# One decoder layer on eight cores: new instruction orders around the two norms and the cross-attention softmax

## The chip, the cores and the metric

The kernel runs on all 8 cores of one Trainium2 chip, each core on its own 512 of the 4096 tokens, with no exchange between cores. A core has five engines with instruction streams of their own: TensorE (PE; its weight loads are PEld), VectorE (DVE), ScalarE (ACT), GpSimd (POOL) and SyncE (SP), which here only issues transfers. They meet through semaphores. The metric is the device time in microseconds of the slowest core; lower is better.

## The reference, cut to what matters

```python
x = layernorm(x + attn(x))              # retention with xpos rotation, decay, group norm, gate, W_O
x = layernorm(x + xattn(x, ctx, ctx))   # 32 heads of 8 in 8 groups: softmax(q k / sqrt(8)) v, Wfc, bfc
x = layernorm(x + ffn(x))               # w1, w2 made ternary by their mean size; exact gelu; b1, b2

def absmean_quant(w):
    scale = jnp.mean(jnp.abs(w))
    mask = (jnp.abs(w) >= scale * 0.7).astype(w.dtype)
    return jnp.sign(w) * mask
```

`x` and `ctx` are (64, 64, 256) float32, the feed-forward part has 1024 hidden columns.

## The kernel before

A core's 512 tokens are two blocks `n` of 256 (four sequences of 64), and a block is two tiles `t` of 128 tokens. Both blocks go through the stages: query and key products, rotation, retention scores and values (`ret_values`, L368), group norm, gate and `ret_out`; first layer norm; cross attention; second norm; feed-forward (`feed_forward`, L549, in four quarters `u` of 256 hidden columns, then `hidden_out`, L567); third norm; store. Every engine's stream is a straight list of calls, written out by hand at the end of its section: that list alone sets the order on the engine, and an engine that reaches a wait holds everything behind it. No planner and no loop decides anything.

The steps that this text follows, with the names in the kernel:

- **Layer norm `k` of block `n`**: `norm_sum`, `norm_stats`, `norm_moments`, `norm_eps` on VectorE (two tiles each, semaphores `a`, `st`, `ag`, `ep`), `norm_rstd` on GpSimd (a power of -0.5, L1177), `norm_apply` (L976 on VectorE, L1183 on GpSimd). Then TensorE transposes the tile (`x1_transposes`, `x2_transposes`), ScalarE copies it to a rounded high part (`high_part`, T_hi, L638) and VectorE subtracts to get the low part (`low_part`, T_lo, L876). Products take high and low parts in turn, for precision.
- **Softmax of block `n`, tile `t`, half `half`** (32 heads in two halves): scores of a tile on TensorE (`cross_scores`, L462, into the PSUM tensor `big`); maximum and shift of each half on VectorE (`softmax_max` L985, `softmax_shift` L993); eight transposes of a half on TensorE (`prob_transposes`, L484, into PSUM `pair0`); exponential on ScalarE (`exponent`, L770); the product with the values, which also sums the weights (`prob_values`, L506); `weight_inverses` and `normalize` on VectorE; `mixed_transposes` on TensorE, `mixed_out` on ScalarE, `cross_out` (L528) on TensorE. The scores of the next tile wait until the shift has read `big`, and the transposes of a half wait until the exponential before has read `pair0`. So the eight halves of a core go one after the other.
- **Ternary weights**: `weight_sizes` and `weight_means` give the thresholds; `first_masks` (VectorE) and `first_ternary` (GpSimd) make `w1q`; `second_signs` (ScalarE: a sign pass L719 and a size pass L722 over 128x2048), `second_mask` (VectorE) and `second_ternary` (GpSimd) make `w2q`.
- **Cross keys**: `ctx_keys` (TensorE) gives the keys of a block in `big`, and `cross_keys` (ScalarE, L738) copies them four times, each with a mask column of `small`.
- **Fillers**: `keep_warm` (L285) issues matmuls of 512 columns on zeros whose results nobody reads.

The list of TensorE around the second block's cross attention reads

```python
            prob_transposes(1, 1, 0)
            x2_transposes(0)
            feed_forward(0, 0)
            feed_forward(0, 1)
            prob_transposes(1, 1, 1)
```

Of the kernel before, what the change touches and what calls it, by code (L numbers as in the profile page):

```python
# [31 lines left out]
TP = TB // P  # L32
# [60 lines left out]
def build(nc, x, xt, ct, wqk, wvg, wo, gnw, gnb, xwq, xwkv, xwfc, xbfc, w1, b1, w2, b2,  # L93
# [5 lines left out]
    with stack:  # L99
# [12 lines left out]
        def sem(name):  # L112
# [93 lines left out]
            kx_ps kx_sb vx_ps vx_sb vd vbd  # L206
# [9 lines left out]
        def tile_done(eng, step, n, t):  # L216

            eng.wait_ge(S[step], TP * n + t + 1)
# [53 lines left out]
        def _(eng):  # L272
# [160 lines left out]
            def x1_transposes(n):  # L433
                landed(eng, "ident_in")
                tile_done(eng, "a1", n, n)
                keep_warm(norm1_bank[n], 2)
                transposes(x1[n], norm1_bank[n], "x1T", n, "x1d")

            def cross_queries(n):
                if n == 0:  # L440
                    tile_done(eng, "a1", n, 1)
                    keep_warm(query_bank[n], 1)
                done(eng, "x1Tl", n)
                eng.wait_ge(S["w_late"], 1)
                project(WXQ, T_hi[n], T_lo[n], query_bank[n], "xq")

            def cross_scores(n, t):

                if t == 1:
                    part_done(eng, "xd", n, 1)  # L450
                elif n == 1:
                    part_done(eng, "xd", 0, 3)
                else:
                    done(eng, "kx_sb", 1)
                    done(eng, "vx_sb", 0)
                    done(eng, "w_thr", 0)
                done(eng, "qx", n)
                for c in range(KC):
                    for b in range(2):
                        for r in range(4):  # L460
                            rows, tok = slice(32 * r, 32 * r + 32), (BS // TP * t + b) * SEQ
                            mm = eng.matmul(big[b * SEQ:(b + 1) * SEQ, r, c, :], qx[n][rows, c, tok:tok + SEQ],  # L462
                                            kx[n][rows, c, 2 * t + b, :, :].rearrange("p j s -> p (j s)"),
                                            start=True, stop=True)
                mm.then_inc(S["xs"], 1)

            def prob_transposes(n, t, half):

                if half == 1:
                    part_done(eng, "xp", n, 2 * t)  # L470
                elif t == 1:
                    part_done(eng, "xp", n, 1)
                elif n == 1:
                    part_done(eng, "xp", 0, 3)
                else:
                    done(eng, "vbd", 0)
                if half == 0:
                    keep_warm(banks[0][0], 2)
# [75 lines left out]
            def hidden_out(n):  # L554

                eng.wait_ge(S["w_quant2"], 1)
                if n == 0:
                    part_done(eng, "h", n, 2)
                quarters, tiles, parts = range(FC // 2), range(TP), (h_hi, h_lo)
# [31 lines left out]
            ctx_keys(1)  # L591
            x1_transposes(0)
            ctx_values()
            weight_means()
# [13 lines left out]
            cross_scores(1, 0)  # L608
            prob_values(0, 1)
            prob_transposes(1, 0, 0)  # L610
            mixed_transposes(0, 1)
            cross_out(0)
            cross_scores(1, 1)
            prob_transposes(1, 0, 1)
# [5 lines left out]
            prob_transposes(1, 1, 1)  # L620
            mixed_transposes(1, 0)
            feed_forward(0, 2)
            prob_values(1, 1)
            feed_forward(0, 3)
            mixed_transposes(1, 1)
            cross_out(1)
            hidden_out(0)
            x2_transposes(1)
            feed_forward(1, 0)
# [6 lines left out]
        def _(eng):  # L636
# [79 lines left out]
            def second_signs():  # L716

                landed(eng, "w2_in")
                eng.activation(w2q[:, :, :].rearrange("p a b -> p (a b)"), w2_raw, ACT.Sign).then_inc(S["w_sign"], 1)  # L719
                eng.wait_ge(S["w_abs"], 2)  # L720
                done(eng, "w_sign", 0)
                eng.activation(w2_raw, w2_raw, ACT.Abs).then_inc(S["w_size"], 1)  # L722
# [11 lines left out]
            def cross_keys(n):  # L734

                done(eng, "kx_ps", n)
                for j in range(XJ):
# [88 lines left out]
            cross_values_spread()  # L826
            second_signs()
            exponent(0, 0, 0)
            exponent(0, 0, 1)
            high_part("x1T", 1)  # L830
            exponent(0, 1, 0)
            cross_queries(1)
            exponent(0, 1, 1)
            mixed_out(0, 0)
            exponent(1, 0, 0)
            mixed_out(0, 1)
            exponent(1, 0, 1)
            exponent(1, 1, 0)
            high_part("x2T", 0)
            exponent(1, 1, 1)  # L840
            eng.preload_act_table_set("gelu_and_others")
            mixed_out(1, 0)
# [18 lines left out]
        def _(eng):  # L861
# [72 lines left out]
            def normed(n):  # L934
# [7 lines left out]
                eng.tensor_tensor(y_g[n][:, :, :], y_g[n][:, :, :], gate[n][:, :, :], ALU.add).then_inc(S["z"], 1)  # L942

# [132 lines left out]
            norm_apply(0, 1, 1)  # L1076
            low_part("x1T", 0)
# [5 lines left out]
            softmax_max(0, 0, 1)  # L1083
            softmax_shift(0, 0, 1)
# [7 lines left out]
            norm_eps(1, 1, 1)  # L1092
            softmax_max(0, 1, 0)
            softmax_shift(0, 1, 0)
            softmax_max(0, 1, 1)
            low_part("x1T", 1)
# [3 lines left out]
            second_mask()  # L1100
            softmax_max(1, 0, 0)
            softmax_shift(1, 0, 0)
            weight_inverses(0, 1)
            normalize(0, 1)
            softmax_max(1, 0, 1)
            softmax_shift(1, 0, 1)
# [8 lines left out]
            softmax_max(1, 1, 0)  # L1115
            softmax_shift(1, 1, 0)
            softmax_max(1, 1, 1)
            low_part("x2T", 0)
            softmax_shift(1, 1, 1)
            weight_inverses(1, 0)  # L1120
            normalize(1, 0)
            weight_inverses(1, 1)
# [42 lines left out]
        def _(eng):  # L1165
# [12 lines left out]

            def norm_apply(n, k, t):

                y = (x1, x2, y_out)[k - 1][n]
                tile_done(eng, f"po{k}", n, t)
                eng.tensor_scalar(y[:, t, :], y[:, t, :], bn2[:, n, k - 1, t, 0:1], rstd[:, n, k - 1, t:t + 1],  # L1183
                                  ALU.subtract, ALU.mult).then_inc(S[("x1d", "x2d", "y3d")[k - 1]], 1)
# [70 lines left out]
            norm_apply(1, 1, 0)  # L1255
            norm_apply(1, 1, 1)
# [4 lines left out]
            norm_apply(0, 2, 0)  # L1261
            norm_apply(0, 2, 1)
# [59 lines left out]
```

## Time and profile before

| what | value |
|---|---|
| time, median of 3 runs | 118.99 us (117.87 to 121.86) |
| the profiled execution: time, and span of its slowest core (core 7) | 119.95 us, 118.2 us |
| spans of the eight cores in it | 114.2 to 118.2 us |
| busy on core 7: PE, PEld, DVE, ACT, POOL | 91.1, 79.3, 76.3, 54.8, 42.4 us |
| mean granted TensorE clock, core 7 and core 0 | 0.921, 0.966 |
| chain that ended last, shares | PE 56%, ACT 21%, issue 7%, DVE 7%, DMA 4% |

The profiled execution is 0.8% above the median. TensorE is the busiest engine, but no engine is full: the chain of waits goes back and forth between engines. The clock column is the share of full TensorE speed that was granted: 1.0 is 2.4 GHz and 0.5 is 1.2 GHz. A start is counted from the first instruction of the core, and the time of a row with a count (x8) runs from the first start to the last end.

### The profile page before, as it was taken

What the parts mean: (1) busy time and instruction counts of PE and PEld (TensorE: products, weight loads), DVE (VectorE), ACT (ScalarE), POOL (GpSimd) and SP (SyncE); (2) the same over time, 40 slices, a digit from 0 to 9 for tenths busy, and PEclk for the clock granted to TensorE, in tenths of its full rate; (3) what the DMA queues carried; (4) which work ended last, traced back from release to release, by engine and by line L of the source; (5) the groups of instructions that cost most, each with busy time, mean ns of one, the idle gap of its engine ahead of it and who ended that gap; (6) DMA issues with size and microseconds to landing.
All of it is one profiled execution on the core that took longest, in us unless ns stands there. A gap on an engine that the chain in (4) does not pass through costs nothing.

```text
span 118.2 us, 2902 instructions; the slowest of 8 cores (114.2 to 118.2 us)
## 1 busy us (share of the span) xinstructions
PE 91.1 (77%) x1219; PEld 79.3 (67%) x1219; DVE 76.3 (65%) x139; ACT 54.8 (46%) x92; POOL 42.4 (36%) x53
## 2 busy tenths in 40 slices
PE   0079989658969996965799998779779958969920
PEld 0079979546658895744596976548679847959910
DVE  4229979999954739999601959497080116487962
ACT  4242276974839777496302542230502996028200
POOL 8600450800400440775910086047000088942021
PEclk9999999999999999998555999999558999999997
DMA  2898999892000000000000000000000000000022
GB/s 50 224 260 268 268 356 314 252 278 74 6 0 6 6 0 0 6 0 0 0 6 0 0 0 6 0 0 6 0 0 0 6 0 0 0 3 0 6 89 89
DMA packets 7181, 7.61 MB, mean 64 GB/s; under 512 B 1536, under 2 KB 6272, under 8 KB 7168
## 3 DMA queue, kind: packets, MB, share of 16 engines
q1 hardware_dynamic: 6752, 7.02, 20.0%
q10 hardware_dynamic: 416, 0.39, 1.0%
q8 instruction: 10, 0.16, 0.6%
q14 instruction: 3, 0.02, 0.1%
HBM read 6.89 MB, written 0.52 MB: 63 GB/s over the span
## 4 chain that ended last, share of the span: by engine, by line
PE 56%; ACT 21%; issue 7%; DVE 7%; DMA 4%; POOL 2%; POOLq 0%; DVEq 0%; ACTq 0%
PE pair L484 7%; PE big L302 7%; PE pair L506 6%; PE big L549 6%; PE pair L567 5%; ACT heads_b L770 4%; DMA heads_a<-in_wqk 4%; PE pair L368 4%; PE pair L302 4%; PE pair L285 3%; ACT q_par L784 3%; PE big L462 3%; ACT w_hi L638 2%; ACT v_kx L738 2%; PE pair L383 2%
## 5 line engine op out<-in xcount | busy, mean ns | idle before, releaser
L770 ACT ACTIVATE heads_b<-pair 128x1024 f32<-128x1024 f32 x8 | 8.2, 1026 | 21.2 <-PE pair L484 21.2
L1177 POOL TENSOR_TENSOR rstd<-rstd,minus_half 128x1 f32<-128x1 f32 x12 | 6.6, 563 | 23.5 <-DVE rstd L969 23.5
L484 PE MATMUL pair<-ident,heads_a 128*128 128x128 f32 x64 | 10.5, 319 | 1.3 <-ACT heads_b L770 1.3
L506 PEld LDWEIGHTS pair<-vx_bd,heads_b 128*64 128x64 f32 x256 | 9.3, 160 | 3.1 <-ACT heads_b L770 2.9
L484 PEld LDWEIGHTS pair<-ident,heads_a 128*128 128x128 f32 x64 | 9.0, 166 | 3.3 <-ACT heads_b L770 1.7
L506 PE MATMUL pair<-vx_bd,heads_b 128*64 128x18 f32 x256 | 9.8, 227 | 1.6 <-ACT heads_b L770 1.6
L985 DVE TENSOR_REDUCE e_max<-big 128x16 f32<-128x1024 f32 x8 | 9.7, 1217 | 1.4 <-PE big L462 1.4
L876 DVE TENSOR_TENSOR T_lo<-pair,T_hi 128x512 fp32r<-128x512 f32 x4 | 2.8, 692 | 11.9 <-ACT T_hi L638 11.9
L1217 POOL TENSOR_TENSOR w_lo<-q_par,w_hi 128x512 fp32r<-128x512 f32 x4 | 5.1, 1276 | 13.6 <-ACT w_hi L638 13.4
L993 DVE TENSOR_TENSOR heads_a<-big,e_max 128x1024 f32<-128x1024 f32 x8 | 9.8, 1222 | 0.2
L549 PE MATMUL big<-T_hi,w1q 128*128 128x256 f32 x32 | 7.6, 323 | 2.2 <-DVE T_lo L876 1.5
L368 PE MATMUL pair<-heads_a,v_kx 128*32 128x64 f32 x256 | 5.0, 221 | 4.0 <-issue 3.4
L285 PE MATMUL pair<-zeros 128*128 128x512 bf16 x21 | 7.9, 441 | 0.0
L784 ACT ACTIVATE q_par<-big,b_sb 128x256 f32<-128x256 f32 x16 | 6.7, 471 | 2.5 <-PE big L549 1.9
L1202 POOL TENSOR_TENSOR w2q<-w2q,w_ge 128x512 fp32r<-128x512 f32 x4 | 4.5, 1158 | 8.8 <-DVE w_ge L1024 8.8
L549 PEld LDWEIGHTS big<-T_hi,w1q 128*128 128x128 f32 x32 | 5.7, 220 | 2.8 <-DVE T_lo L876 1.9
L302 PE MATMUL big<-T_hi,w_hi 128*128 128x256 f32 x8 | 2.4, 401 | 6.7 <-ACT w_hi L638 6.7
L368 PEld LDWEIGHTS pair<-heads_a,v_kx 128*32 128x32 f32 x256 | 4.1, 110 | 5.2 <-issue 4.3
L638 ACT ACTIVATE T_hi<-pair 128x512 fp32r<-128x512 f32 x4 | 2.4, 597 | 11.0 <-PE pair L279 11.0
L549 PE MATMUL big<-T_lo,w1q 128*128 128x256 f32 x32 | 7.2, 310 | 0.2 <-DVE T_lo L876 0.2
L567 PE MATMUL pair<-w2q,w_hi 128*128 128x256 f32 x32 | 6.1, 292 | 0.7 <-POOL w_lo L1217 0.7
L302 PEld LDWEIGHTS big<-T_hi,w_hi 128*128 128x128 f32 x8 | 2.0, 308 | 6.7 <-issue 6.7
(137 smaller groups left out, 245.4 us busy)
## 6 DMA issues: line engine op xcount, KB each, us to landing
w_raw<-in_w SPq DMA_DIRECT2D x2, 1024.0 KB, 12.7
xT_in<-in_xt SPq DMA_DIRECT2D x2, 256.0 KB, 5.5
decay<-in_c_decay SPq DMA_DIRECT2D x1, 512.0 KB, 9.0
cT_in<-in_ct SPq DMA_DIRECT2D x2, 256.0 KB, 7.4
x_in<-in_x SPq DMA_DIRECT2D x2, 256.0 KB, 8.6
out<-x_b SPq DMA_DIRECT2D x3, 128.0 KB, 1.7
heads_a<-in_wqk ACTq DMA_DIRECT2D x1, 256.0 KB, 5.2
heads_a<-in_wqk SPq DMA_DIRECT2D x1, 256.0 KB, 6.8
```

Of the source, the lines that this page charges most:

```text
L285: eng.matmul(bank.rearrange("p a b -> p (a b)"), zeros[:, 0:P], zeros[:, :], start=True, stop=True)
L302: mm = eng.matmul(o[:, oc, :], a[:, w, kc, cols], b[:, kc, :], start=(u == 0 and kc == 0), stop=(u == 2 and kc == KC - 1))
L368: mm = eng.matmul(banks[n][1][32 * r:32 * r + 32, c, t * P + b * SEQ:t * P + (b + 1) * SEQ], v_par[n][:, par, b, t, c * P + 32 * r:c * P + ...
L484: mm = eng.transpose(banks[0][r][:, q // 2, q % 2 * P:(q % 2 + 1) * P], flat[:, at:at + P], ident[:, :])
L506: mm = eng.matmul(pv_heads[n][t][b * SEQ:(b + 1) * SEQ, head:head + 2, :] .rearrange("p h e -> p (h e)"), pT[n][:, r, c, jj, b * SEQ:(b + ...
L549: mm = eng.matmul(big[:, u, oc, :], w1q[:, kc, fc * P:(fc + 1) * P], a[n][:, kc, :], start=(a is T_hi and kc == 0), stop=(a is T_lo and kc ...
L567: mm = eng.matmul(banks[n][t][:, 0, :], a[:, fc, t * P:(t + 1) * P], w2q[:, fc, :], start=(fc == 0 and a is h_hi), stop=(fc == FC - 1 and ...
L770: eng.activation(pT[n][:, 2 * half:2 * half + 2, :, :, :].rearrange("p r a b c -> p (r a b c)"), pairs[0][:, :, :, :].rearrange("p r a b - ...
L784: mm = eng.activation(h_sb[n][:, u % 2, oc, :], big[:, u, oc, :], ACT.Gelu, bias=b1_sb[:, fc:fc + 1])
L985: eng.tensor_reduce(e_max[n][:, heads], score_rows(half), AX.X, ALU.max).then_inc(S["xm"], 1)
L993: eng.tensor_tensor(e_sb[n][:, heads, :], score_rows(half), bcast(e_max[n][:, heads], 2, SEQ), ALU.subtract).then_inc(S["xd"], 1)
L1177: eng.tensor_tensor(r, r, minus_half[:, 0:1], ALU.pow).then_inc(S[f"po{k}"], 1)
```

## The change

All five lists but SyncE's are rewritten, and a few waits and fillers with them:

- On TensorE `ctx_keys(0)` goes between `ret_values(1, 0)` and `ret_values(1, 1)`; `x1_transposes(1)` moves ahead of the second half's scores; `cross_queries(1)` goes ahead of `prob_values(0, 0)`; the last exponentials' transposes go ahead of the feed-forward quarters; `prob_values(1, 1)` and `cross_out(1)` go between the quarters; `x2_transposes(1)` goes into the middle of `hidden_out(0)`. Fillers are fewer on most places, and more ahead of `x1_transposes(1)` (4) and of the second scores (3).
- On ScalarE the first exponential goes ahead of the sign and size passes, two of the eight key passes go, and the table load for gelu now stands ahead of `high_part("x2T", 0)`.
- On VectorE the first norm of block 1 (`norm_sum` to `norm_eps`) goes between the two halves of the first softmax tile, `norm_apply` of (1, norm 1) and (0, norm 2) come over from GpSimd, and two key passes (`first_keys`) come over from ScalarE. The softmax passes of block 1 go ahead of the second norm of block 0.
- GpSimd loses the four `norm_apply` calls.

```diff
             ret_values(1, 0)
+            ctx_keys(0)
             ret_values(1, 1)
-            ctx_keys(0)
             ret_out(0)
...
             prob_transposes(0, 0, 0)
+            x1_transposes(1)
             cross_scores(0, 1)
             prob_transposes(0, 0, 1)
+            cross_queries(1)
             prob_values(0, 0)
-            x1_transposes(1)
             prob_transposes(0, 1, 0)
-            cross_queries(1)
+            cross_scores(1, 0)
             prob_transposes(0, 1, 1)
...
             prob_values(1, 0)
-            prob_transposes(1, 1, 0)
+            prob_transposes(1, 1, 1)
             x2_transposes(0)
+            mixed_transposes(1, 0)
             feed_forward(0, 0)
+            prob_values(1, 1)
             feed_forward(0, 1)
...
+            cross_out(1)
             feed_forward(0, 3)
...
+            hidden_out(0, (0,))
             x2_transposes(1)
+            hidden_out(0, (1,))
...
-                for j in range(XJ):
+                for j in range(2 * n, XJ):
...
+            def first_keys():
+
+                done(eng, "kx_ps", 1)
+                for j in range(2):
+                    mm = eng.tensor_scalar(kx[1][:, :, :, j, :], big[:, 1, :, :].rearrange("p c (s t) -> p c s t", t=SEQ),
+                                           small[:, j:j + 1], None, ALU.mult)
+                mm.then_inc(S["kx_first"], 1)
```

ScalarE around the first exponential (`heads_b0` is the first block's exponentials, `T_hi1` the high part of block 1's first norm). Before:

```order
L719 ACTIVATE w2q<-w2_raw 128x2048
L722 ACTIVATE w2_raw<-w2_raw 128x2048
L770 ACTIVATE heads_b0<-pair0 128x1024 x2
L638 ACTIVATE T_hi1<-pair1 128x512
L770 ACTIVATE heads_b0<-pair0 128x1024
```

In the change:

```order
L774 ACTIVATE heads_b0<-pair0 128x1024
L719 ACTIVATE w2q<-w2_raw 128x2048
L638 ACTIVATE T_hi1<-pair1 128x512
L724 ACTIVATE w2_raw<-w2_raw 128x2048
L774 ACTIVATE heads_b0<-pair0 128x1024
```

One exponential now stands ahead of both passes and one behind them, with T_hi1 in between.

VectorE from the first maximum on (`x11` is block 1 of the first norm). Before:

```order
L985 TENSOR_REDUCE e_max0<-big 128x16
L993 TENSOR_TENSOR heads_a0<-big,e_max0 128x1024
L985 TENSOR_REDUCE e_max0<-big 128x16
L993 TENSOR_TENSOR heads_a0<-big,e_max0 128x1024
L957 TENSOR_TENSOR x11<-pair1,x_in1 128x256 x2
L961 BN_STATS bn6<-x11 128x6 x2
```

In the change:

```order
L998 TENSOR_REDUCE e_max0<-big 128x16
L1006 TENSOR_TENSOR heads_a0<-big,e_max0 128x1024
L970 TENSOR_TENSOR x11<-pair1,x_in1 128x256 x2
L974 BN_STATS bn6<-x11 128x6 x2
L978 BN_AGGR bn2<-bn6 128x2 x2
L982 TENSOR_SCALAR rstd<-bn2 128x1 x2
L998 TENSOR_REDUCE e_max0<-big 128x16
L989 TENSOR_SCALAR x11<-x11,bn2,rstd 128x256 x2
L1006 TENSOR_TENSOR heads_a0<-big,e_max0 128x1024
L881 TENSOR_TENSOR T_lo1<-pair1,T_hi1 128x512
```

The norm and its two applies now stand between the first half's shift and the second half's.

ScalarE at the end of the cross attention (`T_hi0` is now the high part of block 0's second norm). Before:

```order
L770 ACTIVATE heads_b1<-pair0 128x1024 x2
L638 ACTIVATE T_hi0<-pair1 128x512
L770 ACTIVATE heads_b1<-pair0 128x1024
L841 ACT_TABLE_LOAD
L638 ACTIVATE gate_w1<-pair1 128x256
```

In the change:

```order
L774 ACTIVATE heads_b1<-pair0 128x1024 x2
L845 ACT_TABLE_LOAD
L638 ACTIVATE T_hi0<-pair1 128x512
L638 ACTIVATE gate_w1<-pair1 128x256
L788 ACTIVATE q_par0<-big,b1_sb 128x256 x2
```

The last exponential and the table load now stand ahead of T_hi0, on which the first feed-forward quarter waits.

## Rows read from the trace of the kernel before

**Rows 1.** Spans and clocks of the cores, the slowest.
```profile
core 7: 118.2 us, clock 0.921
```

**Rows 2.** Two stretches of core 7: length, PE busy and count, clock, DMA.
```profile
55.00:65.30 10.30, 9.37 (x86) 0.50 0.01 2
...
82.40:89.20 6.80, 5.33 (x26) 0.50 0.00 0
```

**Rows 3.** Timeline of core 7, ScalarE: start, duration (us), line, operation, idle before.
```profile
43.37 2.42 ACT L738 ACTIVATE v_kx<-big,small 128x512 f32<-128x512 f32 x4
...
50.22 1.91 ACT L719 ACTIVATE w2q<-w_raw 128x2048 fp32r<-128x2048 f32 x1
...
54.16 1.03 ACT L770 ACTIVATE heads_b<-pair 128x1024 f32<-128x1024 f32 x1
...
91.75 1.28 ACT L841 ACT_TABLE_LOAD   x1
93.05 0.39 ACT L638 ACTIVATE gate_w<-pair 128x256 f32<-128x256 f32 x1
...
97.80 0.83 ACT L784 ACTIVATE q_par<-big,b_sb 128x256 f32<-128x256 f32 x2
...
98.66 0.64 ACT L638 ACTIVATE w_hi<-q_par 128x512 fp32r<-128x512 f32 x1
```

**Rows 4.** Timeline of core 7, VectorE.
```profile
47.91 1.22 DVE L985 TENSOR_REDUCE e_max<-big 128x16 f32<-128x1024 f32 x1
...
52.70 0.74 DVE L957 TENSOR_TENSOR x<-pair,x_in 128x256 f32<-128x256 f32 x2
...
54.43 1.22 DVE L985 TENSOR_REDUCE e_max<-big 128x16 f32<-128x1024 f32 x1
...
111.44 0.73 DVE L976 TENSOR_SCALAR x_b<-x_b,bn,rstd 128x256 f32<-128x256 f32 x2
```

**Rows 5.** Timeline of core 7, TensorE.
```profile
34.44 0.63 PE L368 MATMUL pair<-heads_a,v_kx 128*32 128x64 f32 x26 [1.11 <-issue]
...
58.32 3.61 PE L506 MATMUL pair<-vx_bd,heads_b 128*64 128x18 f32 x64 [0.69 <-ACT heads_b L770]
...
69.72 2.05 PE L506 MATMUL pair<-vx_bd,heads_b 128*64 128x18 f32 x64
...
74.69 1.97 PE L528 MATMUL pair<-wfc_sb,gate_w 128*128 128x256 f32 x8 [1.26 <-ACT gate_w L638]
76.58 1.12 PE L462 MATMUL big<-v_kx,gate 32*64 32x256 f32 x32
...
77.63 1.09 PE L484 MATMUL pair<-ident,heads_a 128*128 128x128 f32 x8
```

**Rows 6.** Chain of work that ended last, core 7: start, duration, engine, line.
```profile
65.89 1.43 PE pair L302 x12
...
71.77 0.54 PE pair L285 x2
...
86.37 3.43 PE big L549 x16
...
105.21 3.86 PE big L549 x30
```

**Rows 7.** Timeline of core 7, GpSimd.
```profile
97.97 2.68 POOL L1217 TENSOR_TENSOR w_lo<-q_par,w_hi 128x512 fp32r<-128x512 f32 x2 [0.40 <-ACT w_hi L638]
...
100.60 1.09 POOL L1177 TENSOR_TENSOR rstd<-rstd,minus_half 128x1 f32<-128x1 f32 x2
```

**Rows 8.** Timeline of core 1, ScalarE: first and third exponential.
```profile
54.86 1.02 ACT L770 ACTIVATE heads_b<-pair 128x1024 f32<-128x1024 f32 x1
...
62.50 1.03 ACT L770 ACTIVATE heads_b<-pair 128x1024 f32<-128x1024 f32 x1 [0.71 <-PE pair L484]
```

**Rows 9.** Timeline of core 0, ScalarE: third exponential.
```profile
63.87 1.03 ACT L770 ACTIVATE heads_b<-pair 128x1024 f32<-128x1024 f32 x1 [1.75 <-PE pair L484]
```

**Rows 10.** Timeline of core 0, VectorE: T_lo of block 0, second norm.
```profile
82.82 0.69 DVE L876 TENSOR_TENSOR T_lo<-pair,T_hi 128x512 fp32r<-128x512 f32 x1 [2.85 <-ACT T_hi L638]
```

More of the change, by code:

```diff
@@ L454, in cross_scores @@
                     done(eng, "kx_sb", 1)
+                    done(eng, "kx_first", 0)
                     done(eng, "vx_sb", 0)
@@ L552, in feed_forward, with hidden_out @@
                 mm.then_inc(S["f"], 1)
-            def hidden_out(n):
+            def hidden_out(n, tiles=range(TP)):
                 eng.wait_ge(S["w_quant2"], 1)
-                if n == 0:
-                    part_done(eng, "h", n, 2)
-                quarters, tiles, parts = range(FC // 2), range(TP), (h_hi, h_lo)
+                quarters, parts = range(FC // 2), (h_hi, h_lo)
                 for u, t, a in ([(u, t, a) for t in tiles for u in quarters for a in parts] if n == 0 else
@@ L599, in _ @@
             prob_transposes(0, 0, 0)
+            x1_transposes(1)
             cross_scores(0, 1)
             prob_transposes(0, 0, 1)
+            cross_queries(1)
             prob_values(0, 0)
-            x1_transposes(1)
             prob_transposes(0, 1, 0)
-            cross_queries(1)
+            cross_scores(1, 0)
             prob_transposes(0, 1, 1)
             mixed_transposes(0, 0)
-            cross_scores(1, 0)
             prob_values(0, 1)
             prob_transposes(1, 0, 0)
+            cross_scores(1, 1)
+            prob_transposes(1, 0, 1)
             mixed_transposes(0, 1)
             cross_out(0)
-            cross_scores(1, 1)
-            prob_transposes(1, 0, 1)
+            prob_transposes(1, 1, 0)
             prob_values(1, 0)
-            prob_transposes(1, 1, 0)
+            prob_transposes(1, 1, 1)
             x2_transposes(0)
+            mixed_transposes(1, 0)
             feed_forward(0, 0)
+            prob_values(1, 1)
             feed_forward(0, 1)
-            prob_transposes(1, 1, 1)
-            mixed_transposes(1, 0)
+            mixed_transposes(1, 1)
             feed_forward(0, 2)
-            prob_values(1, 1)
+            cross_out(1)
             feed_forward(0, 3)
-            mixed_transposes(1, 1)
-            cross_out(1)
-            hidden_out(0)
+            hidden_out(0, (0,))
             x2_transposes(1)
+            hidden_out(0, (1,))
             feed_forward(1, 0)
@@ L736, in cross_keys @@
                 done(eng, "kx_ps", n)
-                for j in range(XJ):
+                if n == 1:
+                    done(eng, "kx_first", 0)
+                for j in range(2 * n, XJ):
                     mm = eng.activation(kx[n][:, :, :, j, :],
@@ L826, in _ @@
             cross_values_spread()
+            exponent(0, 0, 0)
             second_signs()
[L828 removed]
+            high_part("x1T", 1)
+            second_sizes()
             exponent(0, 0, 1)
[L830 removed]
+            cross_queries(1)
             exponent(0, 1, 0)
[L832 removed]
             exponent(0, 1, 1)
@@ L1092, in _ @@
             norm_eps(1, 1, 1)
+            softmax_max(0, 0, 1)
+            norm_apply(1, 1, 0)
+            norm_apply(1, 1, 1)
+            softmax_shift(0, 0, 1)
+            low_part("x1T", 1)
             softmax_max(0, 1, 0)
@@ L1099, in _ @@
             normalize(0, 0)
-            second_mask()
             softmax_max(1, 0, 0)
             softmax_shift(1, 0, 0)
+            softmax_max(1, 0, 1)
+            softmax_shift(1, 0, 1)
             weight_inverses(0, 1)
             normalize(0, 1)
-            softmax_max(1, 0, 1)
-            softmax_shift(1, 0, 1)
+            second_mask()
+            softmax_max(1, 1, 0)
+            softmax_shift(1, 1, 0)
+            softmax_max(1, 1, 1)
+            softmax_shift(1, 1, 1)
             norm_sum(0, 2, 0)
```

42 lines of the change are left out of this document (15 added, 27 removed).

## The prediction

> **What bounds the kernel now.** I read the spans first: the time is that of the slowest core, core 7 [rows 1]. Then the clock by stretch: on this core TensorE ran at 0.50, the 1.2 GHz level, for 10.30 us from 55 and for 6.80 us from 82.4 [rows 2]. Last the timelines around these two stretches, to tell what the change can save by order from what it can save by clock. No engine is full; one half of the softmax after the other walks from VectorE to TensorE to ScalarE and back.
>
> The price of half rate is best seen by comparing cores at full clock there. From the first exponential to the third, core 1 took 62.50 - 54.86 = 7.64 us [rows 8]. From the third exponential to the end of block 0's second T_lo, core 0 took 83.51 - 63.87 = 19.64 us [rows 9, 10]. Core 7's first exponential started at 54.16 [rows 3], so at full clock that T_lo would have ended at 54.16 + 7.64 + 19.64 = 81.4; its feed-forward started at 86.37 [rows 6], 4.9 us later. The first two feed-forward quarters took 3.43 us for 16 matmuls; at the later pace of 30 in 3.86 they are 2.06 [rows 6], another 1.4. So core 7 without half rate would be 118.2 - 6.3 = **111.9 us** long, and I first lay the changed order out against that, all at full clock.
>
> **The change, part by part.**
>
> *Key products between the value bursts.* The second burst of `ret_values` waited 1.11 us for its instructions [rows 5]. With 12 matmuls in front of it, that wait is covered. But the engines behind are not waiting for TensorE alone there, so I count it with the next edit.
>
> *Two key passes to VectorE.* ScalarE's four took 2.42 us [rows 3], so it gains up to 1.2. VectorE has no such pass in this trace; the bounds are 0.35 us (half of the nearest row) and 0.69 each, that row being T_lo of the same width out of PSUM [rows 10]. I take 0.65, as the width is the same. They stand in VectorE's own queue ahead of the masks and the first maximum, at 47.91 [rows 4]. The gain there is between 0 and 1.2; I take the middle, 0.6: first maximum at 47.3.
>
> *The norm inside the first softmax tile, the first exponential ahead of the weight passes.* The first exponential moves up by the two weight passes, 1.91 us each [rows 3], less what else limits it. But nothing follows from it alone: the second tile's scores need the shift of the second half, and that is now behind the norm. Along VectorE: maximum and shift of one half 2 x 1.22, the norm 54.43 - 52.70 = 1.73, a maximum 1.22, two applies 0.73, a shift 1.22 [rows 4]: 47.3 + 7.3 = 54.6. Then scores 1.12, transposes 1.09 [rows 5]; in TensorE's queue the query product 1.43, a filler 0.27, values 2.05, two fillers 0.54, transposes 1.09 [rows 5, 6]. Neighbouring TensorE blocks overlap by about 0.07 (76.58 + 1.12 against 77.63 [rows 5]), over six joints 0.4. The third exponential starts at 61.8, where the order before at full clock has it too (54.16 + 7.64). **Term: 0.0.** What disappears is the emptiness of TensorE there: block 1's transposes, a query product and seven fillers now fill the place ahead of the first half-rate stretch. I take that stretch as gone.
>
> *Cross attention up to T_lo of block 0.* The chain of the remaining halves: six exponentials 6 x 1.03, five sets of transposes 5 x 1.09, two value products 2 x 2.05, three fillers 3 x 0.27, one half copy 0.39, `cross_out` 1.97, and now, ahead of T_hi, the last exponential's table load of 1.28; then T_hi 0.64 and T_lo 0.69 [rows 3, 5, 6, 10]. Sum 21.5, less four joints, 21.2 against 19.64. **Term: +1.6.** Here the change collects all of the softmax before the feed-forward, which used to start with one half open. GpSimd's lost applies save nothing here: the second norm is done while the halves still run.
>
> At the load I weighed a rule. The row after the load starts at 93.05, 0.02 us behind its end [rows 3], so I count 1.28 us. The Trainium skill, "ScalarE: Activation LUTs", section "What ACT_TABLE_LOAD costs", adds a drain of about 1.38 us to each switch of sets; by that rule this term would be +3.0 and the time 120.5 us. The trace shows no such pause on the side of the load where it would now be felt.
>
> *Feed-forward of block 0, until GpSimd's last low part.* Before: 86.37 to 100.65, 14.3 us [rows 6, 7], less 1.4 for half rate, 12.9. Now: two quarters 2.06, filler and values 2.3, gelu 0.86 and copy 0.64, half copy 0.39, `cross_out` 1.97, a quarter 1.03, gelu and copy 1.5, low part 1.34 [rows 3, 5, 6, 7]: 12.1. **Term: -0.8.** The early softmax pays back less than it cost, because `cross_out(1)` now stands ahead of the last quarter.
>
> *From there to block 1's T_lo.* Before 100.65 to 105.21, 4.6 us. Now the two powers 1.09 are still behind the low part on GpSimd [rows 7]; then an apply 0.37, two transposes 0.27, the second tile of `hidden_out` (16 matmuls at 0.129, 2.06), which now stands behind those transposes, a sum 0.37, T_lo 0.69, and six hand-overs of 0.02 to 0.05: 5.0 [rows 4 to 6, 10]. **Term: +0.4.** The last 13.0 us are untouched.
>
> Sum at full clock: 111.9 + 0.0 + 1.6 - 0.8 + 0.4 = **113.1 us**: the order itself is 1.2 us longer.
>
> *The clock.* The half-rate stretch from 82.4 came after values, waits and transposes with little between. The changed order has such a place again: values, a wait of about 1.1 for the exponential, transposes, and then exponential, load, T_hi and T_lo, 1.03 + 1.28 + 0.64 + 0.69 = 3.6 us in which TensorE has only the transposes of the second norm and of one tile of mixed heads, and no filler. So I expect one half-rate stretch on every core, now over dense work. Priced by rows: values 3.61 against 2.05, +1.6 [rows 5]; two quarters +1.4 [rows 6]; for the last transposes and `cross_out`, no row at half rate, between nothing and a doubling, +3.1; I take half, 1.5. Sum 4.5: 117.6 on core 7. Core 1's first exponential is 0.7 later than core 7's [rows 3, 8], so the slowest core comes to 118.3.
>
> Against the profiled execution (span 118.2, time 119.95, 0.8% above the median) that is a time of 120.05, and in terms of the median **119.1 us: no change**. About 2% is what a measurement of this kernel tells from none.
>
> **The rivals.**
> 1. *The clock stays up, faster.* If the new gap costs only the two quarters (+1.4), the slowest core is 113.1 + 0.7 + 1.4 = 115.2: 116.0 us in terms of the median; with no half rate at all 114.6. For it: the change fills the first empty place, and the quarters that follow the second are dense. Against: the new gap has no filler, and core 7's record shows values counting for little there: half rate began right after a value product.
> 2. *Half rate lasts, slower.* From the point at which the stretch outlasts `prob_values(1, 1)`, the rest of the now dense feed-forward runs in it: two value products +3.1, four quarters +2.7, `cross_out` +2.0: 7.8 instead of 4.5, so 121.6 and 122.5 us by the median. For it: the 10.30 us stretch of core 7 [rows 2] lasted through a value product; with eight cores one is likely to have the worst place. Against: the quarters ended the stretch from 82.4 [rows 2, 6].
> 3. *An edit doesn't do what it says*: the 1.11 us for instructions stay and nothing behind hides them, or VectorE's key passes cost all that ScalarE gains (0.6). Then 119.7 to 120.8 us. No row speaks for it.
>
> **Numbers.** Forecast 0.50, rival 1 0.25, rival 2 0.19, rival 3 0.06. The likeliest time is 119.1 us. The range runs from between rival 1's two times, 115.4, to rival 2's 122.5; the start's bounds of 0.6 lie within. Faster by over 2% (under 116.6) is rival 1 without its upper edge, 0.23; slower (over 121.4) is rival 2 with a little of rival 3, 0.21; within 2% 0.56.
>
> **What will show it.** Right: no half rate from 55 to 65 on most cores; the second exponential no earlier than 56.5, though the first starts near 51; the third near 61.8; T_hi of block 0 directly behind the load, and TensorE idle for about 3 us ahead of the first quarter; one half-rate stretch around 78 to 90; the last low part followed by both powers and only then by block 1's second-norm transposes. Wrong: full clock in that gap, or a chain of halves clearly shorter than 21 us.

## The result and the profile after

The changed kernel takes **124.17 us** (median of 4 runs, 123.83 to 126.73) against 119.40 us for the kernel before on the same chip: ratio **1.0475**, 95% interval 1.035 to 1.060. It is slower; the forecast was 119.1 us, no change, with 122.5 as the upper end. Every kernel is compared with the kernel before on the same chip, where that took 119.4 to 121.0 us. Executions fall into a fast and a slow state, ratios with an interval compare fast ones alone, and since those of e1 and e3 to e7 rest on too few of them for a verdict at 2%, and e8, e10 and e11 have none, these experiments are read by their links below. Of the profiled execution (124.14 us) these are the spans of core 0, of the second latest and the latest core, and of core 7, which set the time before [rows 1]:

```profile
core 0: 117.9 us, clock 0.937
core 1: 120.6 us, clock 0.923
...
core 4: 121.8 us, clock 0.910
...
core 7: 117.4 us, clock 0.921
```

Core 7 came out close to where it was put (117.6), but by luck: it started its first maximum 1.4 us ahead of the forecast (45.95 against 47.3), which made up for what follows, and it is now the earliest of eight. The windows of core 7 (length, PE busy and count, clock, DMA), beside [rows 2]:

```profile
55.00:65.30 10.30, 9.55 (x186) 1.00 0.01 3
81.90:92.10 10.20, 10.10 (x92) 0.50 0.00 0
98.90:102.30 3.40, 3.13 (x14) 0.50 0.00 0
```

The stretch at 55 is at full clock, as forecast. From 82 on TensorE is at 0.50, the 1.2 GHz level, for three times the 3.4 us that most cores of before had there, and busy throughout. All eight cores have this stretch (10.24 us long, from 81.9 to 86.4 on), and seven a second of 3.41 us some 17 us after the start of the first. ScalarE's and VectorE's timelines of core 7 show the order as forecast, link by link:

```profile
49.92 1.02 ACT L774 ACTIVATE heads_b<-pair 128x1024 f32<-128x1024 f32 x1 [1.75 <-PE pair L485]
...
55.47 1.03 ACT L774 ACTIVATE heads_b<-pair 128x1024 f32<-128x1024 f32 x1 [0.44 <-PE pair L485]
...
60.51 1.02 ACT L774 ACTIVATE heads_b<-pair 128x1024 f32<-128x1024 f32 x1 [3.02 <-PE pair L485]
...
78.28 1.02 ACT L774 ACTIVATE heads_b<-pair 128x1024 f32<-128x1024 f32 x1 [1.18 <-PE pair L485]
79.33 1.28 ACT L845 ACT_TABLE_LOAD   x1
80.62 0.60 ACT L638 ACTIVATE T_hi<-pair 128x512 fp32r<-128x512 f32 x1
81.25 0.69 DVE L881 TENSOR_TENSOR T_lo<-pair,T_hi 128x512 fp32r<-128x512 f32 x1 [3.77 <-ACT T_hi L638]
```

T_hi starts 0.01 us behind the load's end (79.33 + 1.28 = 80.61). The drain of about 1.38 us that the Trainium skill, "ScalarE: Activation LUTs", section "What ACT_TABLE_LOAD costs", adds to a switch of sets is not there: the load also starts only 0.03 us behind the exponential (78.28 + 1.02 = 79.30). TensorE of core 7 then, from the last work ahead of the feed-forward:

```profile
78.52 0.38 PE L518 MATMUL pair<-ident,o_q 128*128 128x128 f32 x2
82.00 0.79 PE L550 MATMUL big<-T_hi,w1q 128*128 128x256 f32 x2 [3.10 <-DVE T_lo L881]
...
84.45 3.61 PE L507 MATMUL pair<-vx_bd,heads_b 128*64 128x18 f32 x64
87.99 0.80 PE L550 MATMUL big<-T_hi,w1q 128*128 128x256 f32 x2
...
92.08 1.97 PE L529 MATMUL pair<-wfc_sb,gate_w 128*128 128x256 f32 x8
...
97.99 0.50 PE L566 MATMUL pair<-w2q,w_hi 128*128 128x256 f32 x2 [1.55 <-POOL w_lo L1228]
```

TensorE is empty for 3.10 us, and from the first matmul behind that on it has half rate: the first three quarters and the value product (3.61, full rate 2.05 [rows 5]) run in it, `cross_out` (1.97 [rows 5]) no longer. The second empty place, 1.55 us in `hidden_out` waiting for GpSimd, stands ahead of the second stretch.

For everything that follows I cut each core's run at four rows: start of the first maximum, start of the third exponential, end of block 0's second-norm T_lo, end of block 1's. The table has the medians over the eight cores of one profiled execution per kernel (us; since they are medians, a row need not add up to a span). "Third exp" is counted from the first maximum.

| kernel | first max at | to third exp | to T_lo(0) | to T_lo(1) | to the end |
|---|---|---|---|---|---|
| forecast, core 7, full clock | 47.3 | 14.5 | 21.2 | 17.1 | 13.0 |
| before | 48.1 | 16.3 | 20.1 | 19.1 | 13.0 |
| after | 47.3 | 14.6 | 21.4 | 22.5 | 13.0 |
| e1 filled gap | 47.2 | 14.6 | 21.4 | 19.0 | 13.0 |
| e2 both gaps filled | 46.9 | 14.6 | 21.4 | 17.8 | 13.0 |
| e3 first part | 46.2 | 14.6 | 19.3 | 18.2 | 13.3 |
| e4 second part | 47.4 | 15.6 | 24.2 | 21.3 | 13.3 |
| e5 before, filled | 48.0 | 13.9 | 20.0 | 17.6 | 13.0 |
| e6 load behind T_hi | 46.8 | 14.6 | 20.0 | 17.8 | 13.0 |
| e7 cross_out last | 46.2 | 14.6 | 21.4 | 16.1 | 13.0 |
| e8 first part, filled | 46.6 | 14.6 | 19.3 | 17.6 | 13.3 |
| e9 both moves, filled | 46.8 | 15.0 | 20.4 | 16.1 | 13.0 |
| e10 values later | 47.3 | 14.6 | 21.4 | 22.1 | 13.0 |
| e11 both moves, no filler | 47.3 | 14.6 | 20.2 | 16.0 | 13.0 |
| e12 T_lo first | 47.9 | 14.6 | 20.0 | 14.5 | 13.5 |

### The profile page after: what moved, and what is told of

It reads as the page before. It is cut to its first block, busy times and chain, and to the rows that moved or that the text cites. A ratio compares the mean times of both kernels' runs of the same rounds, so it can differ in the third digit from the quotient of the medians.

```text
span 121.8 us, 2894 instructions; the slowest of 8 cores (117.4 to 121.8 us)
## 1 busy us (share of the span) xinstructions
PE 93.5 (77%) x1210; PEld 81.8 (67%) x1219; DVE 79.6 (65%) x145; ACT 53.4 (44%) x90; POOL 37.8 (31%) x49
## 4 chain that ended last, share of the span: by engine, by line
PE 51%; DVE 15%; ACT 10%; issue 9%; POOL 9%; DMA 3%; POOLq 0%; DVEq 0%; ACTq 0%
PE pair L507 8%; PE big L550 8%; PE pair L485 6%; PE big L302 6%; PE pair L566 5%; ACT heads_b L774 4%; PE pair L368 4%; PE pair L302 4%; POOL w1q L1203 4%; DMA xT_in<-in_xt 3%; POOL rstd L1195 3%; PE big L463 3%; PE pair L289 2%; POOL w_lo L1228 2%; PE pair L529 2%
## 5 line engine op out<-in xcount | busy, mean ns | idle before, releaser
L788 ACT ACTIVATE q_par<-big,b_sb 128x256 f32<-128x256 f32 x16 | 6.7, 471 | 13.9 <-PE big L550 12.9
L550 PE MATMUL big<-T_hi,w1q 128*128 128x256 f32 x32 | 8.5, 353 | 3.1 <-DVE T_lo L881 3.1
L1228 POOL TENSOR_TENSOR w_lo<-q_par,w_hi 128x512 fp32r<-128x512 f32 x4 | 5.1, 1273 | 17.1 <-ACT w_hi L638 17.1
L485 PE MATMUL pair<-ident,heads_a 128*128 128x128 f32 x64 | 9.2, 290 | 1.5 <-ACT heads_b L774 1.2
L485 PEld LDWEIGHTS pair<-ident,heads_a 128*128 128x128 f32 x64 | 7.7, 148 | 3.6 <-ACT heads_b L774 2.6
L1213 POOL TENSOR_TENSOR w2q<-w2q,w_ge 128x512 fp32r<-128x512 f32 x4 | 4.5, 1157 | 14.9 <-DVE w_ge L1037 14.9
L550 PEld LDWEIGHTS big<-T_hi,w1q 128*128 128x128 f32 x32 | 6.3, 240 | 3.4 <-DVE T_lo L881 3.3
L550 PE MATMUL big<-T_lo,w1q 128*128 128x256 f32 x32 | 7.9, 335 | 0.9 <-DVE T_lo L881 0.9
L566 PE MATMUL pair<-w2q,w_hi 128*128 128x256 f32 x32 | 6.6, 313 | 1.6 <-POOL w_lo L1228 1.6
L550 PEld LDWEIGHTS big<-T_lo,w1q 128*128 128x128 f32 x32 | 6.3, 242 | 1.1 <-DVE T_lo L881 1.1
L566 PEld LDWEIGHTS pair<-w2q,w_hi 128*128 128x128 f32 x32 | 5.4, 217 | 1.8 <-POOL w_lo L1228 1.8
L1012 DVE RECIPROCAL o_rec<-pair 128x32 f32<-128x32 f32 x4 | 1.4, 353 | 7.4 <-PE pair L507 7.4
L566 PE MATMUL pair<-w2q,w_lo 128*128 128x256 f32 x32 | 6.2, 299 | 0.0
```

Source lines behind the costliest of these rows:

```text
L550: mm = eng.matmul(big[:, u, oc, :], w1q[:, kc, fc * P:(fc + 1) * P], a[n][:, kc, :], start=(a is T_hi and kc == 0), stop=(a is T_lo and kc ...
L566: mm = eng.matmul(banks[n][t][:, 0, :], a[:, fc, t * P:(t + 1) * P], w2q[:, fc, :], start=(fc == 0 and a is h_hi), stop=(fc == FC - 1 and ...
L788: mm = eng.activation(h_sb[n][:, u % 2, oc, :], big[:, u, oc, :], ACT.Gelu, bias=b1_sb[:, fc:fc + 1])
L1228: eng.tensor_tensor(h_lo[:, part, :], h_sb[0][:, u % 2, :, :], h_hi[:, part, :], ALU.subtract)\
```

## The experiments

My theory after the result: the loss is TensorE's clock, dropped by the empty place that the new order makes ahead of the feed-forward. The rival: the new order is itself longer than I summed, and the clock goes along with it. Line numbers of the experiments lie a few above those of after.

**e1 and e2: fill the empty places.**

```
             mixed_transposes(1, 0)
+            keep_warm(big[:, 0, :, :], 12)
             feed_forward(0, 0)
...
             prob_values(1, 0)
+            keep_warm(big[:, 0, :, :], 4)
             prob_transposes(1, 1, 1)
```

> The changed kernel with twelve filler matmuls (bf16 zeros into a free bank) in TensorE's queue between the mixed-head transposes and the first feed-forward quarter of block 0, and four more ahead of the last probability transposes, where TensorE stands empty for 3.1 and 1.2 us. Nothing else moves. Theory (the loss is clock: the empty place drops TensorE to half rate for 10.24 us over the feed-forward): full rate from 82 on, T_lo of block 0 to T_lo of block 1 shrinks from 22.5 us by about 4, and the time falls from 124.2 to about 120. Rival (the order itself is longer, the clock is a bystander): the section stays within 1 us of 22.5 and the time stays between 123.3 and 125. A third outcome, that fillers run but half rate comes nonetheless, would leave the time at 124 to 125 with half rate in the trace.

e2 adds `keep_warm(banks[0][1], 6)` ahead of the last `hidden_out` quarter of the first tile and 4 ahead of `x2_transposes(1)`.

> As the run before, and besides six fillers ahead of the last hidden products of the first tile of block 0 and four ahead of the second-norm transposes of block 1, where TensorE waits 1.6 us for GpSimd's last low part. Theory: the half-rate stretch of 3.41 us near 99 goes too, another 1.2 us or so: about 118.8, close to the kernel before. Rival (order): 123.3 to 125. If the second stretch sits in the shade of the wait for GpSimd's powers, the time equals that of the run before within 0.4.

Measured: e1 118.98 us, ratio 0.986 (0.979 to 0.993); e2 119.27 us, ratio 0.989 (0.981 to 0.997). TensorE of core 3 in e2, the timeline and two windows:

```profile
78.89 2.75 PE L285 MATMUL big<-zeros 128*128 128x512 bf16 x12
82.14 0.50 PE L552 MATMUL big<-T_hi,w1q 128*128 128x256 f32 x2 [0.51 <-DVE T_lo L887]
```
```profile
82.10:92.30 10.20, 9.30 (x114) 1.00 0.01 2
97.00:100.40 3.40, 2.52 (x21) 1.00 0.00 0
```

The fillers fit into the wait, the feed-forward starts no later (0.05 us behind the end of T_lo), and from there to the tail full clock holds on all eight cores in e2; in e1 five still have the second stretch. T_lo to T_lo falls by 3.5 us in e1 and another 1.2 in e2 (22.46 to 17.83): the clock's price on a median core is **4.6 us**. The rival's share is smaller: at full clock the three links from the first maximum to T_lo(1) take 53.8 us, 1.0 more than I had summed. The whole time of e2 is no better than that of e1: in its slowest core (117.2 us) the first maximum started at 48.9 and half rate came near 69, which no filler of e2 touches.

**e3 and e4: each part of the change alone.** e3 has after's orders up to `prob_transposes(0, 1, 0)` and before's from there; e4 the reverse (`norm_apply` of the part that goes back stands on GpSimd again).

```
 e3, TensorE                         e4, TensorE
 x1_transposes(1)                    cross_scores(0, 1)
 cross_scores(0, 1)                  prob_transposes(0, 0, 1)
 ...                                 ...
 prob_transposes(0, 1, 1)            cross_scores(1, 0)
 mixed_transposes(0, 0)              prob_transposes(0, 1, 1)
 cross_scores(1, 0)                  mixed_transposes(0, 0)
 ... (as before)                     ... (as after)
```

> The first part of the change alone: key products between the value bursts, two key passes on VectorE, the first exponential ahead of the weight passes, the second norm inside the first softmax tile; from the mixed-head transposes of block 0's first tile on, every engine runs in the order of before. Theory: the half-rate stretch from 55 to 65 is gone on all cores and that at 82 to 86 of before stays; the slowest core falls from 118.2 to between 114.5 and 117, the time to 116 to 118.5, faster than before by about 2 us. Rival (the first part itself does harm: it delays some cores' start by up to 3 us and brings half rate at 67 to 71): 120 to 122.5.

> The second part of the change alone: start and first two softmax tiles in the order of before, and from the scores of block 1 on the changed order (all of the softmax ahead of the feed-forward, table load ahead of T_hi, norm applies on VectorE, cross_out of block 1 between the quarters, the split hidden products). Theory: the stretch from 55 to 65 stays as before and the one of 10.24 us over the feed-forward comes on top: slower than before by 3 to 7 us, 122.5 to 127. Rival (the harm is in the first part): within 1.5 us of before, 118 to 121.

Measured: e3 116.08 us, ratio **0.964** (0.950 to 0.978); e4 127.39 us, ratio **1.057** (1.044 to 1.070). The two parts work against each other. Windows of core 5 and core 1 in e3, then of core 4 in e4:

```profile
55.00:65.30 10.30, 9.18 (x166) 1.00 0.01 2
80.10:90.30 10.20, 8.96 (x115) 1.00 0.01 2
```
```profile
81.90:85.30 3.40, 3.40 (x18) 0.50 0.00 0
```
```profile
55.40:65.60 10.20, 8.59 (x84) 0.50 0.01 2
86.10:99.70 13.60, 10.75 (x97) 0.50 0.00 1
```

In e3 the stretch at 55 is gone on all cores and the later one is 3.41 us on four of them, absent on four. In e4 the stretch at 55 to 61 stands on five cores (seven in before), the later one on all, 6.8 to 13.7 us long; the time is 0.4 us above what was expected. So the first part removes half rate and the second makes more of it than there was.

**e5: before, with fillers alone**, to see whether the first part's gain is clock or order. There are ten, two of them ahead of the first value product, which the cut leaves out.

```
+                    if n == 0:
+                        keep_warm(big[:, 0, :, :], 3)
                     part_done(eng, "xd", n, 1)
...
+                    if n == 0 and t == 0:
+                        tile_done(eng, "a1", 1, 1)
+                        keep_warm(banks[1][0], 5)
                     part_done(eng, "xp", n, 2 * t)
```

> The kernel before in its own order, with eleven more filler matmuls in the place where its first half-rate stretch begins: three ahead of the scores of block 0's second tile, five ahead of the second probability transposes, two more ahead of the first value product. What it tells apart: where the gain of the first part alone (ratio 0.964) comes from. If it is the clock from 55 to 65, fillers alone bring most of it: ratio 0.965 to 0.985, and no half rate from 55 to 65. If it is the 1.4 us of the start and the reorder, the fillers bring under 1 us: ratio 0.99 to 1.01.

Measured: 117.32 us, ratio 0.969 (0.946 to 0.993). Windows of core 3 at the two places of [rows 2]:

```profile
55.00:65.30 10.30, 9.64 (x118) 1.00 0.01 2
82.40:89.20 6.80, 6.56 (x100) 1.00 0.01 2
```

Fillers in the old order give nearly what the first part gave. First maximum to third exponential is 13.9 us here and 14.6 in e3: at full clock the first part's order is 0.7 us *longer* in this link, and gives as much back in the next (19.3 in e3 against 20.0). Its gain is clock, and the earlier start. e5 is also the measured full-clock run of the old order, which the forecast had to work out: five of its cores have full clock from 34 us to the tail.

**e6 and e7: two links of the second part**, each against e2; e6 has seven fillers in the shorter wait instead of twelve.

```
 e6:  exponent(1, 1, 1)                       e7:  feed_forward(0, 2)
     +high_part("x2T", 0)                         -cross_out(1)
      eng.preload_act_table_set(...)               feed_forward(0, 3)
     -high_part("x2T", 0)                         +cross_out(1)
```

> The changed kernel with fillers at both places, and the table load behind block 0's second-norm T_hi again instead of ahead of it (seven fillers in the shorter gap instead of twelve). Theory (the order of the second part costs about 2 us against the first part alone, and the load ahead of T_hi is 1.28 us of it): T_lo of block 0 ends 1.3 us earlier against the third exponential (20.1 us instead of 21.4) and the time falls by 1.3, ratio 0.975 to 0.981. Rival (what sets block 0's feed-forward is the last value product and cross_out of block 1, or the load now delays the first gelu): the time moves by less than 0.5, ratio 0.985 to 0.993.

> The changed kernel with fillers at both places, and cross_out of block 1 behind the last feed-forward quarter of block 0 instead of ahead of it. The forecast said that cross_out ahead of that quarter eats what the early softmax pays back. Theory: gelu and GpSimd's low part of that quarter come some 2.5 us earlier, cross_out ends 1.0 us later, the powers of block 1's second norm are held by cross_out alone and end about 1.2 us earlier: from T_lo of block 0 to T_lo of block 1 16.6 us instead of 17.8, ratio about 0.979. Rival (the powers come out no earlier, since cross_out moved back by as much as the queue gained): 17.5 to 18.2 us, ratio 0.986 to 0.993.

Measured: e6 117.22 us, ratio 0.977 (0.951 to 1.002); e7 115.64 us, ratio 0.967 (0.940 to 0.995). The intervals are wide, the links are not: third exponential to T_lo falls from 21.4 to 20.0 in e6, T_lo to T_lo from 17.8 to 16.1 in e7, the other links stay. ScalarE of core 0 in e6, then TensorE and GpSimd of core 3 in e7, and GpSimd of core 3 in e2:

```profile
78.19 1.02 ACT L780 ACTIVATE heads_b<-pair 128x1024 f32<-128x1024 f32 x1 [1.18 <-PE pair L485]
79.12 0.59 ACT L644 ACTIVATE T_hi<-pair 128x512 fp32r<-128x512 f32 x1
79.72 1.28 ACT L852 ACT_TABLE_LOAD   x1
```
```profile
88.80 1.97 PE L529 MATMUL pair<-wfc_sb,gate_w 128*128 128x256 f32 x8
```
```profile
90.12 2.67 POOL L1234 TENSOR_TENSOR w_lo<-q_par,w_hi 128x512 fp32r<-128x512 f32 x2 [0.39 <-ACT w_hi L644]
92.75 1.07 POOL L1201 TENSOR_TENSOR rstd<-rstd,minus_half 128x1 f32<-128x1 f32 x2
```
```profile
94.55 1.07 POOL L1201 TENSOR_TENSOR rstd<-rstd,minus_half 128x1 f32<-128x1 f32 x2
```

In e6 T_hi no longer pays for the load, which runs beside T_lo. In e7 the last two low parts run back to back, and the powers start at 92.75; in e2 it was 94.55, behind a low part that came late because its quarter stood behind `cross_out`.

**e8: e3 with fillers** (7 ahead of the first quarter, 4 ahead of `cross_out(0)`, 2 more ahead of `prob_values(1, 0)`).

> The first part alone, with fillers in TensorE's empty places ahead of the feed-forward: four ahead of cross_out of block 0, two more ahead of the value product of block 1's first tile, seven ahead of the first feed-forward quarter. In the first part alone four of eight cores still had 3.41 us of half rate from 80 to 82 on, and these took 18.9 us from T_lo to T_lo where the others took 17.6. Theory: that stretch goes on all cores; the slowest core loses about 1.3 us, ratio 0.952 to 0.962. Rival (the slowest core is set by when it starts): ratio 0.962 to 0.97.

Measured: 115.52 us against 121.04 for before, 0.954 by the medians. Half rate between 40 us and the tail is gone on all cores and T_lo to T_lo is 17.6 us, as the theory expects, and the ratio lies in its range. But the cores' links are now alike to 0.2 us, and the slowest core (113.4 us in the profile) is the one whose first maximum started last, at 48.7, as the rival says. Against e3 (116.08 us, on another chip) the time moved by 0.6 us; how much of that the stretch is worth is not settled.

**e9: e2 with both moves**, two more fillers ahead of three value products, and seven instead of twelve ahead of the first quarter.

> The changed kernel with fillers at both places, the table load behind T_hi and cross_out of block 1 behind the last quarter, and two more fillers ahead of each value product but the last (some cores had 3.41 us of half rate near 67 in the runs before). Theory (the two moves are separate links of one chain): exponential to T_lo 30.6 us and T_lo to T_lo 16.1, both as in the single runs, so 3.1 us less than with fillers alone; median core about 111, ratio 0.945 to 0.96, faster than any kernel so far. Rival (one of the moves gives back what the other gains, since GpSimd or the first gelu then sets the pace): ratio 0.962 to 0.975.

Measured: 115.21 us, ratio 0.959 (0.952 to 0.966), full clock in these links on all cores. The links add up (20.4 and 16.1), save 0.4 us that the extra fillers cost ahead of the third exponential and another 0.4 behind it.

**e10: after, with `prob_values(1, 1)` behind `feed_forward(0, 1)`**, without fillers.

> The changed kernel without any filler, the last value product moved behind the second feed-forward quarter instead of ahead of it. Question: why half rate lasts 10.24 us here and ends after 3.41 us in most cores of before, where two quarters stand together. Theory (the stretch runs on through the value product that follows the first quarter, and two quarters together end it): half rate from 82 shrinks to 3.41 or 6.83 us, T_lo to T_lo falls from 22.5 to between 19.5 and 21.5, ratio 1.01 to 1.03. Rival (the length comes from the emptiness ahead of it alone): 10.24 us as before, 22 to 23 us, ratio 1.035 to 1.06.

Measured: 125.12 us against 119.93 for before; T_lo to T_lo 22.1. My theory of the length fell. Windows of core 4:

```profile
82.80:86.20 3.40, 3.26 (x15) 0.50 0.00 0
89.60:93.00 3.40, 3.33 (x13) 0.50 0.02 5
99.80:103.20 3.40, 3.06 (x15) 0.51 0.00 0
```

On six cores the long stretch breaks up, but comes back a little later, and their T_lo to T_lo is still 21.9 to 22.2 us; two cores had 17.07 us in one piece. Where the value product stands does not save half rate; the price stays.

**e11: after with both moves, no filler.**

```
-            eng.preload_act_table_set("gelu_and_others")
             high_part("x2T", 0)
+            eng.preload_act_table_set("gelu_and_others")
...
-            cross_out(1)
             feed_forward(0, 3)
+            cross_out(1)
```

> The changed kernel without any filler, with the table load behind T_hi and cross_out of block 1 behind the last quarter. Theory (order and clock are separate costs): the same 3 us as with fillers, ratio 1.015 to 1.03, half rate as in the changed kernel. Rival (without fillers the shorter gap also keeps the clock up): ratio under 1.005. Second rival (the moves' gain is lost in half rate, as the order waits for slow matmuls instead): ratio over 1.035.

Measured: 118.36 us against 119.93 for before, 0.987 by the medians: the first rival. Windows of core 1 and of core 3, and the first quarter of core 1:

```profile
78.40:92.00 13.60, 11.07 (x127) 1.00 0.00 1
```
```profile
78.40:92.00 13.60, 12.55 (x105) 0.50 0.00 0
```
```profile
80.38 0.51 PE L550 MATMUL big<-T_hi,w1q 128*128 128x256 f32 x2 [1.67 <-DVE T_lo L881]
```

With the empty place 1.4 us shorter (1.67 instead of 3.10), six cores kept full clock over the feed-forward and two fell to half rate for 13.65 us, on core 3 from 78.4 on, already ahead of the wait. `cross_out` cannot have kept the clock up where the first quarter begins, since it comes 6.6 us later (86.98 on core 1). So order and clock are not separate costs here: a shorter wait ahead of dense work was worth more than its own length.

**e12: e9 with `low_part("x2T", 1)` ahead of `norm_sum(0, 3, 1)`** on VectorE, and fillers ahead of `prob_values(0, 1)` only.

> The kernel with both moves and fillers, and two things more: block 1's T_lo stands in VectorE's queue ahead of the sum of the second tile of block 0's third norm (it was ready 1.8 us earlier, and TensorE waited 0.89 us for it), and the extra fillers stand only ahead of the value product of block 0's second tile, since those ahead of the other two delayed the third exponential by 0.4 us. Theory: the stall of 0.89 us goes, first to third exponential back to 10.6 us, median core about 110, ratio 0.945 to 0.955. Rival (behind that stall TensorE waits for VectorE's norm instead, or half rate near 67 comes back on some cores): ratio 0.955 to 0.965.

Measured: 113.63 us, ratio **0.952** (0.944 to 0.959), the fastest kernel here, though its interval overlaps that of e9. VectorE of core 2:

```profile
93.83 0.69 DVE L887 TENSOR_TENSOR T_lo<-pair,T_hi 128x512 fp32r<-128x512 f32 x1 [0.19 <-ACT T_hi L644]
95.12 0.42 DVE L976 TENSOR_TENSOR x_b<-pair,x 128x256 f32<-128x256 f32 x1 [0.59 <-PE pair L570]
```

T_lo is done at 94.52, before TensorE's first product with it (95.16). It ends 1.6 us earlier than in e9, and 0.5 of that is given back in the last link, where TensorE's products fill the time.

## Why the prediction was wrong

**The start, -0.6, and the key products: size about right, cause not as forecast.** The first maximum moved by 0.8 us on the median core. On five cores of before the last value burst waited 0.8 to 1.7 us for its instructions; in after none waits over 0.35 there, so that wait is covered as forecast. From the end of the burst ahead of it, `ret_values(1, 0)`, to the first maximum the cores of before took 13.7 to 13.8 us without that wait and 14.9 to 15.7 with it; in after it is 14.0 on six cores and 14.5 and 14.6 on two. So the gain is the covered wait, and of ScalarE's two passes, from which I took the 0.6, nothing shows. The instruction waits of the earlier bursts stayed and vary. TensorE of core 4:

```profile
24.98 0.43 PE L368 MATMUL pair<-heads_a,v_kx 128*32 128x64 f32 x5 [2.14 <-issue]
...
31.49 0.52 PE L368 MATMUL pair<-heads_a,v_kx 128*32 128x64 f32 x18 [1.24 <-issue]
```

**Exponential one to three, term 0.0: right.** 14.6 us from the first maximum, 14.5 forecast. Against the old order at full clock (13.9 in e5) that is 0.7 longer, which takes up the earlier start, as summed. On core 7 the second exponential is at 55.47, the third at 60.51, against 56.5 and 61.8 with a start 1.4 us later.

**Cross attention, +1.6: right.** 21.4 against 21.2; by e5 and e2 the order's part is 21.4 - 20.0 = 1.4, and e6 shows that 1.4 us goes with the load ahead of T_hi. The base was a little short: 19.64 is core 0's, 20.0 that of e5, and with e5's links core 7 without half rate would take 112.4 us, not 111.9.

**Feed-forward, -0.8 and +0.4: the saving did not come.** At full clock T_lo to T_lo is 17.8 in e2 and 17.6 in e5, forecast 17.1 against 17.5: 0.3 longer instead of 0.4 shorter. That `cross_out(1)` stands in the way was seen; e7 sizes it at 1.7 us.

**The clock: the step that failed.** The sum took 6.3 us of half rate off, put one stretch of 4.5 on and added 0.7 for the slowest core. "So I expect one half-rate stretch on every core" was right in kind, wrong in extent and in what it was set against.
- *Extent.* I placed it around 78 to 90 and priced a value product, two quarters and half of the last transposes and `cross_out`. It began behind the empty place and lay over a value product and three quarters, not over `cross_out`; a second followed at 99 to 102, which no term had and which costs 1.2. In sum they cost 4.6 us (e2); that this is near my 4.5 is luck, as the parts are others.
- *What it replaced.* I took 6.3 us of half rate off core 7 and let it stand for all. It was the core with most of it. By e5 the median core of before lost 2.4 us up to the third exponential, 0.1 to T_lo and 1.5 behind it, 4.0 in all; core 1 had no half rate from 55 to 65 at all. So on core 7 the exchange was a gain and on a median core it was a loss of 0.6. With the order's 1.6 (-0.8 + 0.7 + 1.4 + 0.3) a median core's links got 2.2 us longer, where the sum made core 7 0.6 shorter.
- *The slowest core.* "Core 1's first exponential is 0.7 later ... 118.3" let the lateness of one execution stand for the spread of eight cores. In the profiled executions the slowest core stood 1.8 us above the median core in before and 2.9 in after. Core 4 ended at 121.8, 3.5 us above: first maximum at 48.9 instead of 48.0 (0.9), 0.1, T_lo 22.9 us behind the third exponential instead of 21.2 (1.7), T_lo to T_lo 22.5 instead of 21.6 with the clock's 4.5 (0.9; the parts are rounded). Of the 1.7, 1.4 is a 3.41 us stretch that only cores 2 and 4 had (22.9 us there, 21.4 on the other six). It does not follow from a late start: core 1 started last (49.25) without it, core 2 on time (47.4) with it, and what brings it is open. On core 4 it lay over transposes and scores that take 1.09 and 1.12 at full rate [rows 5]:

```profile
68.96 1.59 PE L485 MATMUL pair<-ident,heads_a 128*128 128x128 f32 x8 [0.16 <-issue]
70.47 2.01 PE L463 MATMUL big<-v_kx,gate 32*64 32x256 f32 x32
```

The rest of the 5.1 us between 119.1 and 124.17: 0.95 that I took off to speak in terms of the median, and 0.6 by which the time stands further above the slowest span (2.34 us, 1.75 before).

**The rivals.** Rival 2, half rate lasting through `prob_values(1, 1)` and the dense feed-forward (122.5 us, chance 0.19), is nearest to what happened, but not in its sum: it priced the clock at 7.8 us, with `cross_out` and a fourth quarter, and lacked the second stretch and the late cores. Its "against", that quarters end the stretch, held in before, where two stood together, but e10 shows that putting two together does not help here. Rival 1 would have needed the gap filled: e2. Rival 3 did not occur.

## What to carry to other kernels

Price a clock change on every core, not on the slowest one: take the median core for what a change does, and the slowest for what the spread adds. Where an order collects the waits of two engines into one empty place ahead of dense matmuls, count the dense work behind it at half rate, and try fillers or a shorter wait there before judging the order. Cutting the program at a few fixed instructions and comparing the links of all cores settled in one profile what whole times with 2% intervals could not.

## What the runs showed of the hardware

Twelve filler matmuls (2.75 us) in a wait of 3.1 us, with four in the shorter wait ahead of it, delayed nothing and kept 3.5 us (e1). Without any filler, a wait 1.4 us shorter kept full clock over the feed-forward on six of eight cores (e11).

Instruction waits inside the short value bursts add up to 1.8 to 3.7 us by core in before and to 1.1 to 4.1 in after, though all cores run the same program. Each of those over 0.3 us, on all cores of both kernels, ended 1.2 to 1.6 us after a 16,384-byte packet of the instruction queue had landed, so they are waits for fetched instructions. Half rate came between 24 and 31 us on three cores of before and five of after; nothing here tried to remove these waits, and whether half rate there comes from them is not shown.

What stays open is the time outside the spans: 1.8 to 1.9 us over the slowest span in before, e3, e5 and e8, 2.2 to 2.4 in all kernels with the second part (medians over the runs of each); no row shows where these 0.5 us lie.
